# Coupling cycles: the product on VectorE across partition halves, without exchange DMAs

## The chip, the cores and the metric

The kernel runs on one core of a Trainium2 chip. The metric is the device time of one execution in microseconds, and the time of the kernel before is the median of three runs. The profile is of one execution of its own, whose time stands beside its span below.

## The reference, cut to what matters

Two layers: each is a layernorm, an attention branch `s`, a gate `g = silu(ffn(xn))` and `x = x + s * g`. The change lies in the second layer's ffn, a coupling of 8 chunks of 512 tokens (channels on the partitions here), three cycles long:

```python
def _twist(x):
    o_r, o_i, p_r, p_i = jnp.split(x, 4, axis=-1)
    return jnp.concatenate([p_r, -p_i, -o_r, o_i], axis=-1)
...
out = x
for _ in range(NUM_CYCLES):                      # 3
    tf = _coupling_net(out, ...)                 # 128 -> 128 -> 64 -> 32 -> 1, gelu, sigmoid
    combined = 0.7 * gf + 0.3 * tf
    coupling = BASE_COUPLING + adaptive_range * (combined - 0.5) * 2.0
    out = out + coupling * _twist(out)
return out
```

The twist swaps the two halves of the 128 channels and gives two of the four quarters a minus sign.

## The kernel before, in words

`build_program` runs three stages one after the other: the first layer's attention, its routed experts, and `second_layer`, in which everything here happens. `second_layer` has a part for each engine, and each part is a fixed list of instructions, ordered by the Python loops and held together by semaphores. It has two phases.

**The coupling cycles.** There are ALL = 24 steps n, which are 3 cycles of B = 8 chunks; chunk t = n % 8 is a tile of 128 channels by 512 tokens. `now(n)` (L1472) is the tile that step n reads: a piece of xnT in the first cycle, a piece of `out` (the trace calls it coupled) afterwards. TensorE and ScalarE take four steps as a slot (`for k in range(SLOTS + 1)`, L1744 and L1894): `layer1` to `layer4` are matmuls (L1698, L1704, L1712, L1721) and gelu or tanh (L1861, L1866, L1871, L1878), interleaved so that layer 4 of one slot runs while layer 1 of the next does. Slot k = 6 is the drain, without a new layer 1. VectorE takes the steps in pairs (L2065): `couple(n)` (L2051) makes the coupling with the signs in its scalars, `product(n)` (L2058) multiplies it by the twisted tile, `update(n)` (L2063) adds it to the tile for even n, and GpSimd's `update` (L1550) does so for odd n. Layer 1 of step n + 8 waits for that update.

The twisted tile comes from SP: `swap(n)` (L1507) waits for the update of step n - 8 (in the first cycle for the tile itself) and copies both halves of the partitions crosswise into `swapped`, which is the tile s_tok, by two DMAs (L1513, L1514). The product waits for both (`swap_in`).

**Early work for the second phase** is woven in. `q_k_early(c)` on TensorE (L1591) makes one of four projections of batches 0 and 1, ScalarE reads it (L1809), VectorE casts it to bf16 (`cast`, L1953), and GpSimd splits off two more bf16 parts (`split_one`, three instructions at L1541, L1542 and L1545). The table `EARLY` (L1470) says which c = 0 to 7 goes to which slot. SP's `stack` (L1491) then copies the parts into q_stack and k_stack (L1500), 12 DMAs for each half of a batch; those of batch 0 are issued between the swaps, one pair a step.

**The main passes.** `main` runs for 8 batches: scores (L1609), squares on ScalarE (L1821), masks on VectorE (L1961), weighing (av, L1620), gather and projection. Before the first, `values(0, 0)` (L1595) projects the values of batch 0 on TensorE; VectorE reads them (`read_v`, L1970 to L1972) after two masks, and the first av waits for that. All tiles of the cycles and of the passes that share memory have one name in the trace, a_late.

Of the kernel before, what the change touches and what calls it, by code (L numbers as in the profile page):

```python
# [12 lines left out]
ALU = mybir.AluOpType  # L13
# [3 lines left out]
P = 128  # L17
C = 128
B, T = 8, 512
# [10 lines left out]
PAIRS = ((0, 0), (0, 1), (1, 0), (1, 1), (0, 2), (2, 0))  # L30
# [21 lines left out]
def wait(engine, semaphore, count):  # L52

    if isinstance(count, int) and count <= 0:
        return
    engine.wait_ge(semaphore, count)


def shape_constants():

    ident = np.eye(P, dtype=np.float32)

    tri = np.triu(np.ones((P, P), np.float32))
    ones = np.ones((P, P), np.float32)

    sel = np.zeros((P, 2, NCOMP), np.float32)
    for g in range(NG):
        for j in range(GH):
            h, at = GH * g + j, STRIP * j + (DH + 1) * (g % 2)
            for d in range(DH):  # L70
                sel[at + d, g // 2, h * DH + d] = 1.0
            sel[at + DH, g // 2, C + h] = 1.0

    pairs = np.zeros((P, 2, NCOMP), np.float32)
    for j in range(GH):
        for c in range(NG):
            h, at = GH * j + c, STRIP * j + (DH + 1) * (c % 2)
            for d in range(DH):
                pairs[at + d, c // 2, h * DH + d] = 1.0
            pairs[at + DH, c // 2, C + h] = 1.0  # L80

    sign = np.ones((P, 1), np.float32)
    sign[C // 4:3 * C // 4] = -1.0

    lower = np.zeros((P, EXPERTS * EXPERTS), np.float32)
    lower[:] = np.tril(np.ones((EXPERTS, EXPERTS), np.float32), -1).ravel()

    steps = np.zeros((P, EXPERTS + MOST + ROOM), np.float32)
    steps[:] = np.concatenate([EXPERTS - np.arange(EXPERTS), UNIT * np.arange(MOST), np.arange(ROOM)])

    pad = np.zeros((P, PADS, ROW), np.float32)
    pad[:, :, IDCOL] = (TOPK * TOKENS + P * np.arange(PADS)[None, :] + np.arange(P)[:, None]).astype(np.int32).view(np.float32)
    return np.concatenate([ident, tri, ones, sel.reshape(P, -1), sign, lower, steps, pairs.reshape(P, -1), pad.reshape(P, -1)], axis=1)
# [1297 lines left out]
def second_layer(nc, io, S):  # L1391
# [3 lines left out]
    GROUP = 4  # L1395
# [3 lines left out]
    with ExitStack() as ctx:  # L1399
# [3 lines left out]
        def sem(name):  # L1403
            return ctx.enter_context(nc.semaphore("a1_" + name))
# [30 lines left out]
        xnT, mean_var, out, W = S["xnT"], S["mean_var"], S["out"], S["net"]  # L1435
        bias = W["bias"]
        xc = S["s"]
        swapped = xc[:, :, :].rearrange("p (b t) c -> p b (t c)", b=B)
        half = sb("half", [P, 5])
        means, context = sb("means", [C, B]), sb("context", [C, B])  # L1440
        g1, g2, gt, base = sb("g1", [P, B]), sb("g2", [P, B]), sb("gt", [P, B]), sb("base", [P, B])
# [18 lines left out]
        ROOTED = 1  # L1460
        mm = [sem(f"mm{i}") for i in range(4)]
        lay = [sem(f"layer{i}") for i in range(4)]
        swap_in = [sem(f"swap_in{i}") for i in range(GROUP)]
        coupled, delta_done = sem("coupled"), sem("delta_done")
        updated = [sem("updated_even"), sem("updated_odd")]
        bank = S["bank"]
        B1, B2, B3, B4, G1, G2, G3, AR = range(8)
        block = ctx.enter_context(nc.Block())
        STACK = 16 * 2 * len(PAIRS)
        EARLY = ((0, 1), (2,), (3,), (), (4,), (5,), (6, 7))  # L1470

        def now(n):  # L1472

            t = n % B
            if n < B:
                return xnT[:, T * t:T * (t + 1)]
            return out[t // GROUP][:, t % GROUP, :]

        def wait_now(engine, n):
            if n < B:  # L1480
                wait(engine, stored, n + 1)
            else:
                wait(engine, updated[n % 2], (n - B) // 2 + 1)
# [5 lines left out]
        @block.sync  # L1489
        def _(sp):  # L1490
            def stack(b, par, half, rows=range(len(PAIRS))):  # L1491
                done = stack_b if half else stack_a
                wait(sp, done, STACK * b)
                wait(sp, split, 4 * b + 2 + 2 * half)
                wait(sp, s_mm, 64 * (b - 2) + 32 * (half + 1))
                heads = slice(8 * half, 8 * half + 8)
                for n in rows:
                    for op, (dst, part) in enumerate(((qs, PAIRS[n][0]), (ks, PAIRS[n][1]))):

                        sp.dma_start(dst[par][DQ1 * n:DQ1 * (n + 1), heads, :], parts[2 * half + op][:, part, :]).then_inc(done, 16)  # L1500

            def store(b):
                wait(sp, so_out, 16 * b)
                wait(sp, so_done, b + 1)
                sp.dma_start(io["out"][b].rearrange("(t p) c -> p t c", p=P), so[:, :, :]).then_inc(so_out, 16)

            def swap(n):  # L1507
                t = n % B
                wait_now(sp, n)
                if n < B:  # L1510
                    wait(sp, turned, n + 1)
                wait(sp, delta_done, n - GROUP + 1)
                sp.dma_start(swapped[0:D2, t, :], now(n)[D2:C, :]).then_inc(swap_in[n % GROUP], 16)  # L1513
                sp.dma_start(swapped[D2:C, t, :], now(n)[0:D2, :]).then_inc(swap_in[n % GROUP], 16)  # L1514

            for n in range(ALL):
                swap(n)
                if B <= n < B + 2 * len(PAIRS):
                    half, row = divmod(n - B, len(PAIRS))
                    stack(0, 0, half, (row,))  # L1520
            stack(1, 1, 0)
            stack(1, 1, 1)
            for i in range(B):
                if i + 2 < B:
                    stack(i + 2, i % 2, 0)
                if i >= 1:
                    store(i - 1)
                if i + 2 < B:
                    stack(i + 2, i % 2, 1)
            store(B - 1)  # L1530
            sp.wait_ge(so_out, 16 * B)
# [51 lines left out]
        def _(pe):  # L1583
# [9 lines left out]
            def values(b, par):  # L1593
                for t in range(TT):
                    last = pe.matmul(misc[:, t * P:(t + 1) * P], S["xnT"][:, T * b + t * P:T * b + (t + 1) * P], S["wv1T"],  # L1595
                                     start=True, stop=True)
                last.then_inc(v_mm, 1)
# [109 lines left out]
            def layer3(k):  # L1707
                wait(pe, lay[1], 2 * k + 2)
                wait(pe, lay[2], k)
                for i in range(GROUP):  # L1710
                    at = slice(D2 * (i % 2), D2 * (i % 2 + 1))
                    last = pe.matmul(quad[D3 * i:D3 * (i + 1), 1, :], W["w3"][at, :], h2[(2 * k + i // 2) % 4][at, :],  # L1712
                                     start=True, stop=True, skip_group_check=True)
                last.then_inc(mm[2], 1)
# [29 lines left out]
            for k in range(SLOTS + 1):  # L1744
                n = GROUP * k
                more = k < SLOTS
                if more:
                    layer1(n)
                if k == 0:
                    turn_x(2)  # L1750
                    q_k_early(0)
                if k == 1:
                    context_net(0)
                if k >= 1:
                    layer3(k - 1)
                if more:
                    layer1(n + 1)
                if k == 0:
                    turn_x(3)
                if k == 1:  # L1760
                    context_net(1)
                if k >= 1:
                    layer4(n - GROUP)
                    layer4(n - GROUP + 1)
                if k == 1:
                    context_net(2)
                if more:
                    layer2(2 * k)
                    if k >= 1:
                        for c in EARLY[k]:  # L1770
                            q_k_early(c)
                    layer1(n + 2)
                    if k == 0:
                        turn_x(4)
                        q_k_early(1)
                    layer1(n + 3)
                    if k == 0:
                        turn_x(5)
                if k >= 1:
                    layer4(n - GROUP + 2)  # L1780
                    layer4(n - GROUP + 3)
                if more:
                    layer2(2 * k + 1)
                if k == 0:
                    turn_x(6)
                    turn_x(7)
                if not more:
                    for c in EARLY[k]:
                        q_k_early(c)

            wait(pe, lay[0], ALL)
            values(0, 0)
            for i in range(B):
                main(i, i % 2, i)
            weigh(B - 1, 1, STEPS - 2)
# [151 lines left out]
        def _(dve):  # L1947
# [103 lines left out]
                dve.tensor_scalar(coup[n % 2], tf[n % 2], half[:, 2:3], base[:, t:t + 1], ALU.mult, ALU.add).then_inc(coupled, 1)  # L2051

            def product(n):
                t = n % B
                wait(dve, coupled, n + 1)
                dve.wait_ge(swap_in[n % GROUP], 32 * (n // GROUP + 1))
                wait(dve, updated[n % 2], n // 2)
                dve.tensor_tensor(delta[n % 2], coup[n % 2], swapped[:, t, :], ALU.mult).then_inc(delta_done, 1)  # L2058

            def update(n):  # L2060
                wait(dve, delta_done, n + 1)
# [40 lines left out]
```

## Time and profile before

| | |
|---|---|
| median of 3 runs | 995.34 us (990.94 to 995.45) |
| profiled execution, time | 994.88 us |
| profiled execution, span | 993.0 us |
| mean granted TensorE clock | 0.957 of full speed |
| PE, DVE, ACT, POOL busy in the span | 91%, 70%, 64%, 36% |

PE is TensorE, DVE VectorE, ACT ScalarE, POOL GpSimd, SPq the instructions by which SP issues DMAs. The cycles lie between about 628 and 719 us of the span, and the eight passes behind them. An average over the span says little about a stretch of 90 us, so the windows, the chain of waits and the timeline of that stretch are what is read here. In the timeline, "x2" merges two instructions of a kind in a row: the time is from the start of the first to the end of the last.

### The profile page before, as it was taken

What the parts mean: (1) busy time and instruction counts of PE and PEld (TensorE: products, weight loads), DVE (VectorE), ACT (ScalarE), POOL (GpSimd) and SP (SyncE); (2) the same over time, 40 slices, a digit from 0 to 9 for tenths busy, and PEclk for the clock granted to TensorE, in tenths of its full rate; (3) what the DMA queues carried; (4) which work ended last, traced back from release to release, by engine and by line L of the source; (5) the groups of instructions that cost most, each with busy time, mean ns of one, the idle gap of its engine ahead of it and who ended that gap; (6) DMA issues with size and microseconds to landing.
All of it is one profiled execution on the core that took longest, in us unless ns stands there. A gap on an engine that the chain in (4) does not pass through costs nothing. (4 is left out here: it accounts for less than half of the span.)

```text
span 993.0 us, 18406 instructions
## 1 busy us (share of the span) xinstructions
PE 902.0 (91%) x6682; PEld 462.3 (47%) x6682; DVE 697.6 (70%) x1064; ACT 634.9 (64%) x1378; POOL 358.5 (36%) x343
## 2 busy tenths in 40 slices
PE   4699999999999999989999989799679999999996
PEld 2233444344444444448888877322233444434443
DVE  7779899998989999603333358786857667766644
ACT  4458677778787878843333223576467778787774
POOL 4021010224343332005566631464645446645200
PEclk9579799999999999999999999999789999999999
DMA  7732526050504000027777461159997999999700
GB/s 224 252 149 88 211 71 234 25 188 22 177 24 175 27 24 23 2 56 215 216 214 212 147 194 64 42 101 143 148 106 74 101 114 103 104 103 113 83 11 22
DMA packets 80958, 114.31 MB, mean 115 GB/s; under 512 B 12930, under 2 KB 57988, under 8 KB 78436
## 3 DMA queue, kind: packets, MB, share of 16 engines
q1 hardware_dynamic: 73668, 94.87, 48.6%
q0 software_dynamic: 6352, 17.86, 5.2%
q8 instruction: 53, 0.87, 0.4%
q14 instruction: 37, 0.30, 0.1%
q10 hardware_dynamic: 848, 0.40, 0.1%
HBM read 56.00 MB, written 33.57 MB: 90 GB/s over the span
## 5 line engine op out<-in xcount | busy, mean ns | idle before, releaser
L916 DVE TENSOR_REDUCE a_nmax<-quad 128x2 f32<-128x1024 f32 x256 | 302.0, 1220 | 30.8 <-PE quad L527 28.7
L726 ACT ACTIVATE a_probs<-bank 128x512 f32<-128x512 f32 x339 | 190.8, 598 | 55.3 <-PE bank L544 35.0
L1821 ACT ACTIVATE a_late<-quad 128x256 f32<-128x256 f32 (+3 forms) x512 | 180.4, 463 | 39.8 <-PE quad L1609 39.1
L1961 DVE SCALAR_TENSOR_TENSOR a_late<-a_late,const 128x512 f32<-128x512 f32 x128 | 117.2, 923 | 74.1 <-ACT a_late L1821 73.6
L556 PE MATMUL av<-a_probs,a_va 128*32 128x256 f32 x2048 | 167.3, 399 | 0.9 <-ACT a_probs L726 0.6
L527 PE MATMUL quad<-k_stack,q_stack 24*128 24x512 f32 x512 | 132.5, 519 | 9.8 <-DVE a_nmax L916 5.4
L544 PE MATMUL bank<-q_stack,k_stack 26*128 26x512 f32 x339 | 136.9, 506 | 4.0 <-DMA q_stack<-a_nparts 2.5
L726 ACT ACTIVATE a_probs<-misc 128x512 f32<-128x512 f32 x173 | 103.4, 598 | 23.8 <-PE bank L544 17.5
L1238 POOL DMA_INDIRECT expert_rows<-m_ob,m_xr x78 | 75.4, 967 | 108.0 <-DVE m_ob L1348 81.6
L1609 PE MATMUL quad<-q_stack,k_stack 96*128 96x256 bf16 (+3 forms) x512 | 103.7, 303 | 7.8 <-ACT a_late L1821 4.0
L1620 PE MATMUL av<-a_late,a_va 128*32 128x512 f32 (+3 forms) x1024 | 97.0, 452 | 5.3 <-DVE a_late L1972 4.5
L440 POOL DMA_INDIRECT sorted_rows<-x_rows,a_slot x64 | 62.1, 971 | 104.1 <-PE av L556 101.7
L1341 DVE TENSOR_TENSOR m_hid<-m_act,quad 128x512 f32<-128x512 f32 x55 | 37.4, 684 | 85.1 <-PE quad L1269 74.8
L544 PEld LDWEIGHTS bank<-q_stack,k_stack 26*128 26x128 f32 x339 | 53.6, 185 | 74.8 <-issue 36.0
L544 PE MATMUL misc<-q_stack,k_stack 26*128 26x512 f32 x173 | 87.3, 505 | 0.0
L1609 PEld LDWEIGHTS quad<-q_stack,k_stack 96*128 96x128 bf16 x512 | 44.3, 97 | 86.8 <-ACT a_late L1821 62.9
L1541 POOL TENSOR_TENSOR a_rest<-a_full,a_parts 128x512 f32<-128x512 f32 x32 | 42.6, 1332 | 90.7 <-DVE a_parts L1953 89.8
L556 PEld LDWEIGHTS av<-a_probs,a_va 128*32 128x32 f32 x2048 | 40.8, 109 | 69.4 <-issue 44.6
L1313 ACT ACTIVATE m_act<-bank 128x512 f32<-128x512 f32 x55 | 32.8, 597 | 51.9 <-PE bank L1264 51.9
L527 PEld LDWEIGHTS quad<-k_stack,q_stack 24*128 24x128 f32 x512 | 49.1, 190 | 27.4 <-DVE a_nmax L916 23.6
L1308 ACT ACTIVATE m_xt<-quad 128x256 f32<-128x256 f32 x39 | 14.9, 383 | 66.7 <-PE quad L1250 66.7
L544 PEld LDWEIGHTS misc<-q_stack,k_stack 26*128 26x128 f32 x173 | 31.9, 185 | 32.1 <-issue 16.9
(280 smaller groups left out, 1374.9 us busy)
## 6 DMA issues: line engine op xcount, KB each, us to landing
m_wu<-packed_weights SPq DMA_DIRECT2D x39, 384.0 KB, 3.6
spread<-a_parts SPq DMA_DIRECT2D x48, 256.0 KB
q_stack<-a_parts SPq DMA_DIRECT2D x96, 128.0 KB, 7.3
k_stack<-a_parts SPq DMA_DIRECT2D x96, 128.0 KB, 7.7
q_stack<-spread SPq DMA_DIRECT2D x7, 1024.0 KB, 5.1
k_stack<-spread SPq DMA_DIRECT2D x7, 1024.0 KB, 7.4
sorted_rows<-in_shape_constants POOLq DMA_DIRECT2D x5, 1040.0 KB, 5.5
m_xr<-sorted_rows SPq DMA_DIRECT2D x39, 130.0 KB, 3.1
```

Source lines behind the costliest of these rows:

```text
L440: pool.indirect_dma_start(S["sorted"], bass.IndirectOffsetOnAxis(ap=slot[k][:, t:t + 1], axis=0), S["rows"][:, t, :], None).then_inc(done, 16)
L527: last = pe.matmul(row_slot(n)[:, k, :], qs[b % 4][at, c, qt * P:(qt + 1) * P].bitcast(F32R), ks[b % 4][at, c, :].bitcast(F32R), start=Tru ...
L544: pe.matmul(col_bank(n)[:, :], ks[b % 4][at, c, kt * P:(kt + 1) * P].bitcast(F32R), qs[b % 4][at, c, :].bitcast(F32R), start=True, stop=Tr ...
L556: last = pe.matmul(av[STRIP * j:STRIP * (j + 1), at], va[b % 2][:, kt, GH * j + c, :], probs[:, (GH * s + j) % 8, at], start=(kt == 0 and ...
L726: act.activation(probs[:, (GH * s + j) % 8, :], col_bank(n)[:, :], ACT.Exp, scale=scale).then_inc(col_free, 1)
L916: dve.tensor_reduce(nmax[quad % 2][:, at:at + 2 * TT:TT], row_slot(n)[:, :, :], AX_X, ALU.max, negate=True)\
L1238: pool.indirect_dma_start(S["outcome"], bass.IndirectOffsetOnAxis(ap=to, axis=0), ob[u % NX][:, k, :], None).then_inc(returned[u % NX], 16)
L1541: pool.tensor_tensor(r[:, :], f[:, :], pt[:, 0, :], ALU.subtract).then_inc(rested, 1)
L1609: pe.matmul(quad[:, n % 4, kt * P:T], ks[par][:, h, kt * P:(kt + 1) * P], qs[par][:, h, kt * P:T], start=True, stop=True).then_inc(s_mm, 1)
L1620: last = pe.matmul(av[STRIP * j:STRIP * (j + 1), kt * P:T], va[par][:, kt, GH * g + j, :], probs[:, (64 * b + 4 * t + j) % 12, kt * P:T], ...
L1821: act.activation(probs[:, (64 * b + n) % 12, kt * P:T], quad[:, n % 4, kt * P:T], ACT.Square, bias=1.0, scale=0.25)\
L1961: dve.scalar_tensor_tensor(out=blocks, in0=blocks, scalar=1.0, in1=S["tri"][:, None, :].broadcast_to([P, GH, P]), op0=ALU.add, op1=ALU.mul ...
```

## The change

The two DMAs of each step are gone. The product reads the coupling and the tile from one half of the partitions and writes the other half of delta, in two instructions, one for each direction. As the coupling now lies on the partition of the source, the sign constant is turned round. SP's queue keeps only the stacks: both halves of batch 0, then those of batch 1. `EARLY` puts one projection into each slot from 1 to 6, and the values' projection moves in front of layer 4 in the drain.

```diff
-    sign = np.ones((P, 1), np.float32)
-    sign[C // 4:3 * C // 4] = -1.0
+    sign = -np.ones((P, 1), np.float32)
+    sign[C // 4:3 * C // 4] = 1.0
...
-        EARLY = ((0, 1), (2,), (3,), (), (4,), (5,), (6, 7))
+        EARLY = ((0, 1), (2,), (3,), (4,), (5,), (6,), (7,))
...
-            def swap(n):
-                t = n % B
-                wait_now(sp, n)
-                if n < B:
-                    wait(sp, turned, n + 1)
-                wait(sp, delta_done, n - GROUP + 1)
-                sp.dma_start(swapped[0:D2, t, :], now(n)[D2:C, :]).then_inc(swap_in[n % GROUP], 16)
-                sp.dma_start(swapped[D2:C, t, :], now(n)[0:D2, :]).then_inc(swap_in[n % GROUP], 16)
-
-            for n in range(ALL):
-                swap(n)
-                if B <= n < B + 2 * len(PAIRS):
-                    half, row = divmod(n - B, len(PAIRS))
-                    stack(0, 0, half, (row,))
+            stack(0, 0, 0)
+            stack(0, 0, 1)
             stack(1, 1, 0)
             stack(1, 1, 1)
...
                 if k >= 1:
                     layer3(k - 1)
+                if not more:
+                    wait(pe, lay[0], ALL)
+                    values(0, 0)
...
-            wait(pe, lay[0], ALL)
-            values(0, 0)
             for i in range(B):
                 main(i, i % 2, i)
...
             def product(n):
-                t = n % B
                 wait(dve, coupled, n + 1)
-                dve.wait_ge(swap_in[n % GROUP], 32 * (n // GROUP + 1))
+                wait_now(dve, n)
                 wait(dve, updated[n % 2], n // 2)
-                dve.tensor_tensor(delta[n % 2], coup[n % 2], swapped[:, t, :], ALU.mult).then_inc(delta_done, 1)
+                for to, of in ((slice(0, D2), slice(D2, C)), (slice(D2, C), slice(0, D2))):
+                    last = dve.tensor_tensor(delta[n % 2][to, :], coup[n % 2][of, :], now(n)[of, :], ALU.mult)
+                last.then_inc(delta_done, 1)
```

VectorE, from step 8 (the second cycle) to step 13, before. a_late holds tf, the coupling and delta, s_tok the twisted tile, coupled the tile itself, and the cast makes a part of an early projection:

```order
L2051 TENSOR_SCALAR a_late<-a_late,a_half,a_base 128x512 x2
L2058 TENSOR_TENSOR a_late<-a_late,s_tok 128x512 x2
L2063 TENSOR_TENSOR coupled<-coupled,a_late 128x512
L2051 TENSOR_SCALAR a_late<-a_late,a_half,a_base 128x512 x2
L2058 TENSOR_TENSOR a_late<-a_late,s_tok 128x512 x2
L2063 TENSOR_TENSOR coupled<-coupled,a_late 128x512
L2051 TENSOR_SCALAR a_late<-a_late,a_half,a_base 128x512 x2
```

The same steps on VectorE after the change, whose lines are numbered 13 lower there:

```order
L2038 TENSOR_SCALAR a_late<-a_late,a_half,a_base 128x512 x2
L2045 TENSOR_TENSOR a_late<-a_late,coupled 64x512 x4
L2051 TENSOR_TENSOR coupled<-coupled,a_late 128x512
L1940 CAST a_parts<-a_full 128x512
L2038 TENSOR_SCALAR a_late<-a_late,a_half,a_base 128x512 x2
L2045 TENSOR_TENSOR a_late<-a_late,coupled 64x512 x4
L2051 TENSOR_TENSOR coupled<-coupled,a_late 128x512
```

Two products of 128 partitions became four of 64, and a cast came in behind the first update of this slot, which had none.

TensorE in the drain, before: layer 3 of the last slot, its four layers 4, two early projections, the values and the first scores.

```order
L1712 MATMUL quad<-a_late,net_w 32x512 x4
L1721 MATMUL quad<-a_late,net_w 128x512 x4
L1591 MATMUL misc<-xnT,w1T 128x512 x2
L1595 MATMUL bank<-w1T,xnT 128x128 x4
L1609 MATMUL quad<-q_stack,k_stack 128x512 x4
```

And after:

```order
L1698 MATMUL quad<-a_late,net_w 32x512 x4
L1581 MATMUL bank<-w1T,xnT 128x128 x4
L1707 MATMUL quad<-a_late,net_w 128x512 x4
L1577 MATMUL misc<-xnT,w1T 128x512
L1595 MATMUL quad<-q_stack,k_stack 128x512 x4
```

The values stand between layer 3 and layer 4 now, and one projection is left in the drain.

## Rows read from the trace of the kernel before

**Rows 1.** Windows: stretch, us, busy (count) of PE, PEld, DVE, ACT, POOL, PEclk, DMA, GB/s.
```profile
650.00:660.00 10.00, 10.00 (x35) 2.79 (x34) 9.32 (x11) 7.71 (x13) 7.68 (x5) 1.00 0.46 107
690.00:695.00 5.00, 4.01 (x11) 1.09 (x12) 3.85 (x5) 2.45 (x5) 1.64 (x1) 1.00 1.10 141
695.00:700.00 5.00, 2.98 (x16) 0.52 (x12) 2.48 (x3) 2.27 (x4) 1.64 (x1) 1.00 1.14 153
700.00:705.00 5.00, 3.40 (x5) 1.13 (x5) 3.48 (x4) 1.37 (x2) 4.09 (x3) 0.52 1.12 127
```

**Rows 2.** Chain of waits, from 600 us: start, length, what the chain went through.
```profile
685.38 12.07 DMA s_tok<-coupled
...
698.79 10.41 DMA s_tok<-coupled
...
722.95 1.93 PE av L1620 x8
```

**Rows 3.** Timeline, opening of the cycles: start, us, engine, line, idle before.
```profile
647.97 0.29 DVE L2044 TENSOR_SCALAR a_base<-a_gt,a_half 128x8 f32<-128x8 f32 x1 [4.74 <-ACT a_gt L1888]
...
648.29 1.00 DVE L2051 TENSOR_SCALAR a_late<-a_late,a_half,a_base 128x512 f32<-128x512 f32 x2
...
650.58 2.00 POOL L1550 TENSOR_TENSOR coupled<-xnT,a_late 128x512 f32<-128x512 f32 x1 [6.52 <-DVE a_late L2058]
```

**Rows 4.** Timeline, one group of two iterations, VectorE and GpSimd.
```profile
652.53 1.35 POOL L1541 TENSOR_TENSOR a_rest<-a_full,a_parts 128x512 f32<-128x512 f32 x1
...
654.08 3.20 DVE L2058 TENSOR_TENSOR a_late<-a_late,s_tok 128x512 f32<-128x512 f32 x2
...
655.32 1.42 POOL L1545 TENSOR_TENSOR a_parts<-a_rest,a_parts 128x512 bf16<-128x512 f32 x1
...
657.36 1.67 POOL L1550 TENSOR_TENSOR coupled<-xnT,a_late 128x512 f32<-128x512 f32 x1 [0.63 <-DVE a_late L2058]
...
659.69 1.28 DVE L2058 TENSOR_TENSOR a_late<-a_late,s_tok 128x512 f32<-128x512 f32 x2
...
660.90 0.68 DVE L2063 TENSOR_TENSOR coupled<-xnT,a_late 128x512 f32<-128x512 f32 x1
...
661.05 2.00 POOL L1550 TENSOR_TENSOR coupled<-xnT,a_late 128x512 f32<-128x512 f32 x1 [2.02 <-DVE a_late L2058]
```

**Rows 5.** Timeline, products behind exchange DMAs, and the update 21 of GpSimd.
```profile
682.78 0.69 DVE L2058 TENSOR_TENSOR a_late<-a_late,s_tok 128x512 f32<-128x512 f32 x1 [2.58 <-DMA s_tok<-coupled]
...
697.52 0.69 DVE L2058 TENSOR_TENSOR a_late<-a_late,s_tok 128x512 f32<-128x512 f32 x1 [2.90 <-DMA s_tok<-coupled]
...
705.98 0.69 DVE L2058 TENSOR_TENSOR a_late<-a_late,s_tok 128x512 f32<-128x512 f32 x1 [2.45 <-DMA s_tok<-coupled]
...
710.41 1.98 POOL L1550 TENSOR_TENSOR coupled<-coupled,a_late 128x512 f32<-128x512 f32 x1 [2.02 <-DVE a_late L2058]
```

**Rows 6.** Groups by shape, VectorE: busy us, mean ns of one, idle before.
```profile
L928 DVE TENSOR_TENSOR a_nparts<-quad,a_nparts 16x128 fp32r<-16x128 f32 x32 | 8.9, 278 | 1.1
...
L1985 DVE TENSOR_TENSOR a_late<-bank,a_rden 128x256 f32<-128x256 f32 x8 | 3.4, 425 | 0.3
```

**Rows 7.** Timeline, the end of the cycles and the first av.
```profile
717.17 1.64 POOL L1550 TENSOR_TENSOR coupled<-coupled,a_late 128x512 f32<-128x512 f32 x1 [0.63 <-DVE a_late L2058]
...
717.62 1.49 DVE L1953 CAST a_parts<-a_full 128x512 bf16<-128x512 f32 x1
...
719.03 2.24 DVE L1961 SCALAR_TENSOR_TENSOR a_late<-a_late,const 128x512 f32<-128x512 f32 x2
...
722.12 0.68 DVE L1972 COPY a_late<-bank 128x512 f32<-128x512 f32 x1
...
722.95 1.93 PE L1620 MATMUL av<-a_late,a_va 128*32 128x512 f32 x8 [4.54 <-DVE a_late L1972]
```

**Rows 8.** Timeline, the values' matmuls and one stack issue.
```profile
707.94 0.59 SPq L1500 DMA_DIRECT2D q_stack<-a_parts  x1
...
712.50 1.71 PE L1595 MATMUL bank<-w1T,xnT 128*128 128x128 f32 x8
```

More of the change, by code:

```diff
@@ L1437, in second_layer @@
         xc = S["s"]
-        swapped = xc[:, :, :].rearrange("p (b t) c -> p b (t c)", b=B)
         half = sb("half", [P, 5])
@@ L1462, in second_layer @@
         lay = [sem(f"layer{i}") for i in range(4)]
-        swap_in = [sem(f"swap_in{i}") for i in range(GROUP)]
         coupled, delta_done = sem("coupled"), sem("delta_done")
```

## The prediction

> **What bounds the kernel now.** The change lies in one stretch, the coupling cycles of the second layer, so I read its windows first. From 650 to 660 us TensorE is busy 10.00 of 10 us, VectorE 9.32 and GpSimd 7.68; from 695 to 700 us they have only 2.98, 2.48 and 1.64 of 5, and in the next 5 us TensorE's granted clock is 0.52, its lower level of 1.2 GHz for nearly all of it [rows 1]. So the first half of the cycles is full and the second half has holes. The chain of waits says what the holes are: pieces of 12.07 and 10.41 us that end with an exchange DMA into s_tok, and from 722.95 us TensorE's av matmuls, which go on to the end of the kernel [rows 2]. What moves the start of that av work moves the end.
>
> The timeline of the full half shows more than "VectorE is busy". GpSimd's update of 650.58 could start only when VectorE's update and cast were over, and lasts 2.00 us for it; the two products of 654.08 take 3.20 us while GpSimd's three split instructions run, but 1.28 us at 659.69 when GpSimd has nothing to do [rows 3, 4]. They take turns: one SBUF-to-SBUF instruction of VectorE, then one of GpSimd. Each pair of chunks (n, n+1) is an **iteration** of couple, couple, product, product, update on VectorE and one update on GpSimd; two iterations are a group, with one split and one cast in it. From the end of GpSimd's update at 652.58 (650.58 + 2.00) to that at 659.03 (657.36 + 1.67) the iteration with the split takes 6.45 us, and from there to 663.05 (661.05 + 2.00) the other takes 4.02: a group of **10.47 us** [rows 3, 4]. VectorE has next to no idle time in it that GpSimd does not fill. It is bound by the two in turn, and TensorE, with about 10 us of work [rows 1], is just covered.
>
> **What is removed.** 48 DMAs and the wait of each product on them. VectorE sat idle for them by name for 2.58, 2.90 and 2.45 us, before the products of 682.78, 697.52 and 705.98 [rows 5]. The whole loss is read from the groups: GpSimd's update 21 ends at 712.39 (710.41 + 1.98), five groups after 652.58. Five undisturbed groups would be 52.35 us, and they took 59.81: **7.46 us** to gain. That is an upper end, since the group without a split could have been shorter than 10.47, and now it gets a split too.
>
> **What is added.** Each product becomes two instructions of 64 partitions: 24 more. What is one worth? No row has 64 partitions, but a tensor_tensor of 16x128 takes 278 ns and one of 128x256 takes 425 ns; with 0.68 us for 128x512 the three lie on one line in columns, about 1 ns each, and 16 partitions against 128 do not show [rows 4, 6]. So half the partitions cost a full instruction. Back to back, starts are 0.605 us apart ((660.90 - 659.69) / 2), though each lasts 0.68: the next one starts while the last one ends [rows 4]. That overlap is shown only for instructions that start at the same partition. The new ones read from 64 and write to 0, then the reverse, and the update behind them goes back to 0. So the price of one lies between 0.605 and 0.71, the latter being the duration and the 0.03 us of gap that stand where VectorE waits for its own result (648.26 to 648.29) [rows 3]. I take 0.68, no overlap and no gap, for the four products and the update.
>
> The Trainium skill, VectorE: DVE Perf Modes, section "Two Vector instructions with no wait between them", speaks against the change here: an instruction whose first input or whose output starts in another 32-partition quadrant than those of the instruction before it is held until all earlier ones have finished. By that rule the sum below is 1004.3 us or more; without it, at 0.605, it would be 1000.7, the first rival. No row of this trace holds such a pair.
>
> An iteration without a split then grows by 5 x 0.68 - 3 x 0.605 = 1.59 us. In one with a split two of the products start behind a GpSimd instruction anyway, so their lost overlap costs nothing: 1.59 - 2 x 0.075 = 1.44. Six of each: 9.54 + 8.64 = **18.2 us**. GpSimd's work stays the same and takes its turns as before, so nothing of this is hidden: the group goes to 10.47 + 3.03 = 13.5 us, and TensorE, with its 10 us, waits for VectorE. The layers' path from an update to the tanh of the next cycle has two iterations of time, which grow with the rest.
>
> **What is moved.** Casts and splits go one to a group, so chunk 7's cast no longer stands behind the last update. Behind GpSimd's last update (717.17 + 1.64 = 718.81) TensorE's av starts 4.14 us later, since VectorE does a cast, two masks of 2.24 us against GpSimd's split, and the copies of the values [rows 7]. Without cast and split: a mask behind GpSimd's update 0.55, as the products of 654.08 have it behind a split instruction, another 0.60, the memsets and copies 1.53 (721.27 to 722.80) and 0.15 to the matmul: 2.83. **1.3 us** less [rows 4, 7]. The values' matmuls in the drain come while TensorE waits for tanh and layer 3, and cost nothing; if the cover were gone they would cost at most the 1.71 us that they take now [rows 8]. Their read-out stays behind the second mask. On SP's queue the stacks now wait for the splits alone, with no swap between them: 24 issues of 0.6 us [rows 8], each dozen done long before the scores or the casts need it. The new waits of the product, on the chunk's own last update, are for one eight chunks back; nobody queues behind them for long.
>
> **Sum**, against the profiled execution's own 994.88 us (span 993.0, the rest lies around it): 994.88 + 18.2 - 7.46 - 1.3 = 1004.3. The median of the runs shown is 0.46 above that execution, so I forecast **1004.5 us**, 0.9% slower. Differences within 0.5% (990.4 to 1000.3) are about what a measurement of this kernel cannot tell from no change.
>
> **Rivals.**
> 1. The overlap stays, 0.605 an instruction: 12 x 1.21 = 14.5 added, 994.88 + 14.5 - 7.5 - 1.3 = 1000.7. For it: every back-to-back pair in these rows overlaps. Against it: none of them changes its partitions. 22%, about half of it within 0.5%.
> 2. Faster. The place is the product. If 64 partitions cost half of 128, or if they left GpSimd free to run beside them, two halves would cost what one product did, nothing is added, and 7.46 + 1.3 come off: 986.1. It decides at 8.76 / 24 = 0.36 us an added instruction; below that the change gains. Against it: 16 partitions cost what 128 do [rows 6]. 8%.
> 3. TensorE's clock. It now has 10 us of work in 13.5 and stands still for 1 to 2 us in every iteration. In this trace it stayed at the upper level through 690 to 695 us with 4.01 of 5 us busy, and after 695 to 700 us with 2.98 it stood at 0.52 [rows 1]. If it falls again and again, 5 us at the lower level do 2.5 us less work, of which the group's idle 3.5 us take up most; I estimate one us a group from that, and a longer path through the layers: about 1010. The Trainium skill, TensorE: Matmul & The Clock Gate, Part 1: The HAM clock gate, has the lower level as the default and activity as what releases it. 15%.
> 4. The cycles get longer, but the masks, gates and stacks of the first main pass make up for half of it, or the holes were worth more than the groups show: 994 to 1000. For it: the first pass has waits of its own. Against it: the chain is av and scores there, with no DMA that would come earlier. 10%.
> My forecast has the remaining 45%.
>
> **Numbers.** The forecast's own bounds are 1002 to 1007 (0.67 to 0.71 an instruction). With rivals 1 and 3 the range is 998 to 1010, which leaves out rival 2 and half of 4. Slower by over 0.5%: 45 + 15 + 11 and a little of rival 4, 73%. Within 0.5%: 11 + 7, 18%. Faster by over 0.5%: rival 2 and a rest, 9%.
>
> **What would show it.** Right: 48 products of 64x512 at 0.67 to 0.72 us, or about 1.6 behind a split; starts 0.68 apart, not 0.60; groups of 13 to 14 us between every second GpSimd update, all alike; VectorE hardly idle from 648 us to its last update, which comes about 10 us later than 717.7; no DMA in the chain there; av less than 3 us behind GpSimd's last update. Wrong: products of 0.4 us or less, GpSimd's splits and updates at 1.16 us beside them, or groups of 10 to 11 us with TensorE full (rival 2); starts 0.60 apart (rival 1); a granted clock near 0.5 in stretches before 700 us (rival 3).

## The result, and the profile of the changed kernel

| | before | after |
|---|---|---|
| median, 10 runs each, same chip | 994.84 us | 1006.8 us (1003.81 to 1008.03) |
| ratio, 95% interval | | 1.0121 [1.0099, 1.0143] |
| profiled execution: time, span | 994.88, 993.0 us | 1007.66, 1005.7 us |
| cycles: from the end of a_base (648.26 us before, 650.61 after) to the end of the last update | 70.56 us | 83.48 us |
| last update to the first av matmul | 4.14 us | 2.83 us |
| first av matmul to the end | 270.1 us | 268.8 us |

The kernel is 1.2% slower: the forecast was 1004.5, its range 998 to 1010. The spans differ by 12.7 us: 12.9 in the cycles, -1.3 in front of av, and two differences that are no part of the change. The cycles begin 2.4 us later and the time from av to the end is 1.3 us shorter, but in the profiles of all kernels of this study the cycles began between 640.9 and 652.5 us and the rest took 267.9 to 270.6, whatever was edited.

The windows of the changed kernel (stretch, us, busy (count) of PE, PEld, DVE, ACT, POOL, PEclk, DMA, GB/s): the opening, one whole group, and three pieces.

```profile
650.00:660.00 10.00, 9.46 (x34) 2.61 (x33) 9.48 (x13) 7.15 (x13) 4.92 (x4) 1.00 1.17 110
677.20:691.10 13.90, 11.92 (x34) 3.17 (x34) 13.65 (x16) 7.71 (x12) 7.69 (x6) 0.88 1.04 99
690.00:695.00 5.00, 3.52 (x4) 0.94 (x4) 4.88 (x8) 0.84 (x2) 1.77 (x1) 0.67 0.01 1
705.00:710.00 5.00, 4.66 (x8) 1.42 (x8) 4.89 (x7) 1.37 (x2) 1.41 (x1) 0.66 1.18 118
725.00:735.00 10.00, 2.44 (x6) 0.62 (x5) 9.88 (x10) 3.50 (x9) 6.54 (x5) 0.50 0.35 50
```

The holes of [rows 1] are gone: VectorE is busy 13.65 of 13.90 us. TensorE, which had been full, is not, and its granted clock falls to 0.5 to 0.7 in pieces. The chain of waits (start, us, what) no longer holds a DMA in this stretch, where [rows 2] had two pieces of over 10 us; it goes through VectorE's couplings, products and masks up to av:

```profile
684.33 1.84 DVE a_late L2038 x2
686.19 1.52 DVE a_late L2045
687.73 1.56 DVE a_late L2045
...
736.92 1.94 PE av L1606 x8
```

The timeline of the changed kernel, VectorE and GpSimd, shows a group of two iterations to set beside [rows 4] (the product is now L2045, the coupling L2038, the updates L2051 and L1536, the cast L1940, the split L1527 to L1531).

```profile
650.32 0.29 DVE L2031 TENSOR_SCALAR a_base<-a_gt,a_half 128x8 f32<-128x8 f32 x1 [4.74 <-ACT a_gt L1875]
...
676.85 0.69 DVE L2051 TENSOR_TENSOR coupled<-xnT,a_late 128x512 f32<-128x512 f32 x1
676.90 1.80 POOL L1536 TENSOR_TENSOR coupled<-xnT,a_late 128x512 f32<-128x512 f32 x1 [2.04 <-DVE a_late L2045]
677.46 1.98 DVE L2038 TENSOR_SCALAR a_late<-a_late,a_half,a_base 128x512 f32<-128x512 f32 x2
679.47 2.80 DVE L2045 TENSOR_TENSOR a_late<-a_late,coupled 64x512 f32<-64x512 f32 x4
682.30 0.69 DVE L2051 TENSOR_TENSOR coupled<-coupled,a_late 128x512 f32<-128x512 f32 x1
682.35 1.77 POOL L1536 TENSOR_TENSOR coupled<-coupled,a_late 128x512 f32<-128x512 f32 x1 [3.65 <-DVE a_late L2045]
682.91 1.49 DVE L1940 CAST a_parts<-a_full 128x512 bf16<-128x512 f32 x1
684.33 1.83 DVE L2038 TENSOR_SCALAR a_late<-a_late,a_half,a_base 128x512 f32<-128x512 f32 x2
684.49 1.39 POOL L1527 TENSOR_TENSOR a_rest<-a_full,a_parts 128x512 f32<-128x512 f32 x1 [0.37 <-DVE a_parts L1940]
686.19 4.51 DVE L2045 TENSOR_TENSOR a_late<-a_late,coupled 64x512 f32<-64x512 f32 x4
690.74 0.69 DVE L2051 TENSOR_TENSOR coupled<-coupled,a_late 128x512 f32<-128x512 f32 x1
690.79 1.77 POOL L1536 TENSOR_TENSOR coupled<-coupled,a_late 128x512 f32<-128x512 f32 x1 [2.04 <-DVE a_late L2045]
```

From one VectorE update to the next: 5.45 us without a split (676.85 to 682.30), 8.44 with one (to 690.74), together 13.89. Read the four products of 679.47: the update behind them starts 2.83 us after the first of them, so a product costs **0.7075 us**, where products and updates of before start 0.605 apart [rows 4]. Each 64-partition product lasts 0.69 us, as long as a 128-partition one, and starts only when the one before it is over. The groups, read between every second end of GpSimd's updates, are 13.84 to 13.89 us long, all five; before they were 10.47, 10.13, 12.01, 14.74 and 12.46.

The view of the product's line (smallest, median and largest duration in ns, first and last start in us):

```profile
L2045 DVE TENSOR_TENSOR a_late<-a_late,coupled x32: 684/687/1556, 679.5 to 731.6; 64x512 f32<-64x512 f32 x32
L2045 DVE TENSOR_TENSOR a_late<-a_late,xnT x16: 684/687/1555, 651.7 to 676.1; 64x512 f32<-64x512 f32 x16
```

The end of the cycles in the timeline, VectorE and GpSimd, to set beside [rows 7]:

```profile
732.33 1.76 POOL L1536 TENSOR_TENSOR coupled<-coupled,a_late 128x512 f32<-128x512 f32 x1 [2.04 <-DVE a_late L2045]
732.89 2.35 DVE L1948 SCALAR_TENSOR_TENSOR a_late<-a_late,const 128x512 f32<-128x512 f32 x2
736.10 0.68 DVE L1959 COPY a_late<-bank 128x512 f32<-128x512 f32 x1
```

All 48 products are there, and those beside a split last 1.53 to 1.56 us. GpSimd's last update ends at 734.09 and av starts at 736.92.

### The profile page after: what moved, and what is told of

It reads as the page before. It is cut to its first block and busy times, and to the rows that moved or that the text cites. A ratio compares the mean times of both kernels' runs of the same rounds, so it can differ in the third digit from the quotient of the medians.

```text
span 1005.7 us, 18358 instructions
## 1 busy us (share of the span) xinstructions
PE 906.4 (90%) x6682; PEld 461.2 (46%) x6682; DVE 720.8 (72%) x1088; ACT 635.0 (63%) x1378; POOL 358.0 (36%) x343
## 5 line engine op out<-in xcount | busy, mean ns | idle before, releaser
L1606 PE MATMUL av<-a_late,a_va 128*32 128x512 f32 (+3 forms) x1024 | 96.5, 450 | 10.3 <-DVE a_late L1959 9.5
L1527 POOL TENSOR_TENSOR a_rest<-a_full,a_parts 128x512 f32<-128x512 f32 x32 | 42.4, 1324 | 92.4 <-DVE a_parts L1940 91.7
```

The source lines that it names most:

```text
L1527: pool.tensor_tensor(r[:, :], f[:, :], pt[:, 0, :], ALU.subtract).then_inc(rested, 1)
L1606: last = pe.matmul(av[STRIP * j:STRIP * (j + 1), kt * P:T], va[par][:, kt, GH * g + j, :], probs[:, (64 * b + 4 * t + j) % 12, kt * P:T], ...
```

## The experiments

The theory (T1): VectorE and GpSimd take turns on what they read and write, so the sum of VectorE's instructions and of GpSimd's splits and updates sets a group; an added 64-partition product costs a whole instruction, and about a tenth of a microsecond more, because it does not start before the one ahead of it has ended (0.7075 us against 0.605). Rivals: a half product is cheap and something else holds the group (the path through TensorE and ScalarE, its clock); or the loss is in what was moved and not in the products.

All ratios are to the kernel before, measured along with it on the same chip. "Group" is the usual group with a split in it; cycles and groups are from one profile of each kernel.

| kernel | median us | ratio [interval] | cycles | group |
|---|---|---|---|---|
| before | 993.6 to 996.6 | 1 | 70.56 | 10.47 |
| after | 1006.8 | 1.0121 [1.0099, 1.0143] | 83.48 | 13.86 |
| 1: one product of 128 partitions | 985.48 | 0.9893 [0.9863, 0.9923] | 63.25 | 10.44 |
| 2: two products of 128 partitions | 999.76 | 1.0032 [1.0011, 1.0053] | 77.40 | 12.85 |
| 3: products in pairs | 1004.33 | 1.0087 [1.0053, 1.0121] | 83.03 | 13.80 |
| 4: old places of the early work | 1006.02 | 1.0107 [1.0077, 1.0137] | 82.02 | 13.85 |
| 5: pairs, later wait | 1005.22 | 1.0105 [1.0066, 1.0143] | 81.45 | 13.52 |
| 6: all updates on VectorE | 1003.40 | 1.0084 [1.0056, 1.0113] | 78.33 | 13.03 |
| 7: before, all updates on VectorE | 995.28 | 0.9992 [0.9970, 1.0013] | 69.36 | 9.84 |
| 8: 5 and 6, splits on VectorE, coupling on ScalarE | 993.38 | 0.9979 [0.9955, 1.0003] | 70.96 | 11.34 |
| 9: no coupling instruction, splits on VectorE | 987.89 | 0.9944 [0.9925, 0.9963] | 66.94 | 11.10 |
| 10: as 9, splits on GpSimd | 990.88 | 0.9977 [0.9953, 1.0000] | 69.48 | 11.58 |
| 11: values behind the cycles | 1004.46 | 1.0105 [1.0074, 1.0136] | 83.43 | 13.85 |

**1 and 2. What the DMAs cost, and what a half product costs.** Experiment 1 has one product of 128 partitions; experiment 2 has two, both from partition 0 to partition 0. Both leave out the exchange of the halves, so they do not compute the kernel's result, and both keep all else of the changed kernel. The diff shown is that of experiment 1.

```diff
-                for to, of in ((slice(0, D2), slice(D2, C)), (slice(D2, C), slice(0, D2))):
-                    last = dve.tensor_tensor(delta[n % 2][to, :], coup[n % 2][of, :], now(n)[of, :], ALU.mult)
-                last.then_inc(delta_done, 1)
+                dve.tensor_tensor(delta[n % 2], coup[n % 2], now(n), ALU.mult).then_inc(delta_done, 1)
```

> Each product of the changed kernel is one instruction of 128 partitions again, from the tile itself; the twist (the exchange of the halves) is left out, so nothing is exchanged at all. If the loss is the added instructions, a group falls from 13.86 us to about 10.5 (TensorE's 10 us is then the next bound), six groups give back 20 us, and the time is about 986 us, 0.991 of the kernel before. If the loss came from the moved casts and splits, from the stacks or from TensorE's clock, the groups stay above 12.5 us and the time above 1000 us.

> Each product is two instructions of 128 partitions from partition 0 to partition 0 (one into a spare tile, one into delta); the exchange of the halves is left out. As many instructions as in the changed kernel, twice the partitions, no change of partition. If the price is the instruction plus a hold at each change of the start partition, starts are 0.605 us apart, a group is about 12.8 us and the time 1001 us. If the price goes by partitions, it is slower than the changed kernel, over 1015 us. If the change of partitions costs nothing, it is the same as the changed kernel, 1007 us.

Measured 985.48 and 999.76. The cycles of experiment 1 are 7.3 us shorter than before, where I had 7.46: that is what taking out the DMAs gave, net of the new table `EARLY`, which experiment 1 has too. Its timeline on VectorE has two products and the update 0.60 us apart, as before:

```profile
679.16 1.28 DVE L2044 TENSOR_TENSOR a_late<-a_late,coupled 128x512 f32<-128x512 f32 x2
680.36 0.68 DVE L2049 TENSOR_TENSOR coupled<-coupled,a_late 128x512 f32<-128x512 f32 x1
```

Experiment 2 adds 24 full products and 14.15 us, 0.59 each. Its timeline on VectorE:

```profile
686.28 0.68 DVE L2045 TENSOR_TENSOR a_late<-a_late,coupled 128x512 f32<-128x512 f32 x1
686.88 0.68 DVE L2045 TENSOR_TENSOR s_tok<-a_late,coupled 128x512 f32<-128x512 f32 x1
687.48 0.68 DVE L2045 TENSOR_TENSOR a_late<-a_late,coupled 128x512 f32<-128x512 f32 x1
688.08 0.68 DVE L2051 TENSOR_TENSOR coupled<-coupled,a_late 128x512 f32<-128x512 f32 x1
```

They start 0.60 apart and last as long as the halves of the changed kernel. So a 64-partition product costs no less than a 128-partition one, which rules out the cheap half product. From here to the changed kernel it is 6.1 us, or 1.0 us a group, with as many instructions; what is left for it is the change of partitions, which 3 and 5 test.

**3 and 5. The hold alone.** The two products that read one half stand together, then the two that read the other. In 3 the waits of both steps stand ahead of the first product; in 5 each stands ahead of its own. The diff shown is that of 5.

```diff
+            def products(n):
                 for to, of in ((slice(0, D2), slice(D2, C)), (slice(D2, C), slice(0, D2))):
-                    last = dve.tensor_tensor(delta[n % 2][to, :], coup[n % 2][of, :], now(n)[of, :], ALU.mult)
+                    for m in (n, n + 1):
+                        if of.start:
+                            wait(dve, coupled, m + 1)
...
+                        last = dve.tensor_tensor(delta[m % 2][to, :], coup[m % 2][of, :], now(m)[of, :], ALU.mult)
```

> The four half products of an iteration in another order: both chunks in one direction, then both in the other. All are still there and all cross. If only a change of the start partition against the instruction ahead is held, three of the five instructions are held instead of five, a held start costs 0.11 us, and 12 iterations save 2.0 to 2.6 us: 1004.5 us. If every crossing instruction is held whatever came before it, nothing changes: 1006.8 us.

> The paired order again, but each first half product waits for its own chunk's coupling alone, so the first of the four no longer waits for the coupling instruction just ahead of it (0.30 us of gap in every iteration of the run before). If holds follow the change of start partition, the second of each pair starts 0.61 us behind the first, two held starts of 0.09 us fewer in each iteration: groups of 13.5 us instead of 13.85, cycles 2 us shorter, 1004.7 us. If the order of the halves does not matter, groups stay at 13.85.

The timelines on VectorE, of 3 and then of 5:

```profile
678.73 2.60 DVE L2047 TENSOR_TENSOR a_late<-a_late,coupled 64x512 f32<-64x512 f32 x4 [0.30 <-DVE a_late L2038]
681.36 0.69 DVE L2054 TENSOR_TENSOR coupled<-coupled,a_late 128x512 f32<-128x512 f32 x1
```

```profile
676.97 2.60 DVE L2047 TENSOR_TENSOR a_late<-a_late,coupled 64x512 f32<-64x512 f32 x4
679.60 0.69 DVE L2054 TENSOR_TENSOR coupled<-coupled,a_late 128x512 f32<-128x512 f32 x1
```

Four products take 2.63 us instead of 2.83: the second of a pair starts while the first still runs. In 3 the first product waits 0.30 us for the coupling just ahead of it, which eats the gain. So 1004.33 lies at the 1004.5 that I expected by chance: the group is 13.80, and the cycles are only 0.45 us shorter. In 5 that wait is gone, and the group falls to 13.52, as expected. The times of 3 and 5 cannot tell this from the changed kernel; the groups do. The Trainium skill, VectorE: DVE Perf Modes, section "Two Vector instructions with no wait between them", states when an instruction is held until all earlier ones have finished: when its input or its output starts in another quadrant (a group of 32 partitions) than that of the one before. The traces agree, at 0.7075 us from start to start in the changed kernel against 0.60 in experiment 2.

**4 and 11. What was moved.** 4 puts the table `EARLY` back, 11 the projection of the values.

```diff
-        EARLY = ((0, 1), (2,), (3,), (4,), (5,), (6,), (7,))
+        EARLY = ((0, 1), (2,), (3,), (), (4,), (5,), (6, 7))
```

```diff
-                if not more:
-                    wait(pe, lay[0], ALL)
-                    values(0, 0)
...
+            wait(pe, lay[0], ALL)
+            values(0, 0)
             for i in range(B):
                 main(i, i % 2, i)
```

> The changed kernel with the table of early projections of the kernel before: no projection in slot 3, two in the drain, the last cast and split behind the last update again. If VectorE and GpSimd take turns and nothing else bounds a group, the group without split falls from 13.9 to about 10.3 us, the cycles end 3.5 us earlier, and the cast and split behind them cost 1.3 us again: 1004.6 us. If the spread of the splits was a gain of its own, it is slower: 1008 us or more.

> The changed kernel with the projection of the first sequence's values back behind the cycles' last layers in TensorE's program, the one part of the change not undone so far. If that part is worth nothing, 1006.8 us within 0.3%; rival: it is worth up to 2 us either way, since its matmuls stand ahead of the last iterations' fourth layers in TensorE's queue.

With the old table av starts 4.13 us behind the last update instead of 2.83, so the new one is worth 1.3 us there, but the cycles are 1.5 us shorter: together nothing. My expectation of this group was wrong. The group without a split took 12.48 us, not 10.3, as VectorE waited for tanh (timeline on VectorE):

```profile
680.02 1.13 DVE L2038 TENSOR_SCALAR a_late<-a_late,a_half,a_base 128x512 f32<-128x512 f32 x2 [1.17 <-ACT a_late L1865]
...
686.65 1.12 DVE L2038 TENSOR_SCALAR a_late<-a_late,a_half,a_base 128x512 f32<-128x512 f32 x2 [1.95 <-ACT a_late L1865]
```

The window of 4 around the first of them, behind the one ahead of it:

```profile
670.00:675.00 5.00, 1.81 (x4) 0.79 (x3) 4.92 (x6) 1.16 (x3) 2.51 (x2) 0.70 0.62 91
675.00:680.00 5.00, 5.00 (x9) 1.14 (x9) 3.73 (x6) 2.07 (x4) 1.77 (x1) 0.50 1.18 109
```

TensorE had been busy 1.81 us of the 5 before that window and ran at the lower level (1.2 GHz) in it. The two iterations without a split took 5.85 and 6.63 us, where others without one in this kernel took 5.43, so the waits cost 1.6 us net. Experiment 1 has groups of 10.4 to 10.6 us with TensorE busy 5.00 of 5 us at a clock of 1.00 (660 to 665 us), so TensorE's work alone does not need 12.48. That points to the clock as the cause, but no run changes the clock alone, and it is not shown. The groups of 13.86 us in the changed kernel hid the fall. In 11 cycles and group are those of the changed kernel, and the ratio lies in its interval: the place of the values is worth nothing that shows.

**6 and 7. The turns.** GpSimd's 12 updates go to VectorE, the fuller engine, in the changed kernel (6) and in the kernel before (7).

```diff
-                    if k >= 1:
-                        update(GROUP * (k - 1) + 2 * i + 1)
...
                 update(n)
+                update(n + 1)
```

> The changed kernel with GpSimd's twelve updates on VectorE, behind its own. If the two engines take turns on a resource, GpSimd's 1.14 us in each iteration become 0.61 on VectorE, and a coupling that hid 0.17 behind it is exposed: 0.37 to 0.54 us an iteration, 12 iterations, 1000.3 to 1002.4 us although VectorE, the busier engine, gets more work. If the engines work side by side, VectorE's chain grows by 12 x 0.61 and the time is 1014 us.

> The kernel before with the same move of the twelve updates to VectorE; exchange DMAs stay. By turn-taking the two undisturbed groups go from 10.47 to about 10.0, where TensorE bounds them; the groups that wait for DMAs keep their length. 1 to 2 us faster than the kernel before. If the engines work side by side it is 3 us slower or more.

The cycles of 6 are 5.15 us shorter although VectorE got more work. The median says it less sharply: 1003.40 is 1 us above what I expected, and the intervals of its ratio and of the changed kernel's overlap. Running side by side, at 1014 us, is excluded all the same. The timeline of 6, then that of 7:

```profile
685.66 1.29 DVE L2049 TENSOR_TENSOR coupled<-coupled,a_late 128x512 f32<-128x512 f32 x2
686.87 1.00 DVE L2036 TENSOR_SCALAR a_late<-a_late,a_half,a_base 128x512 f32<-128x512 f32 x2
```

```profile
683.80 0.69 DVE L2056 TENSOR_TENSOR a_late<-a_late,s_tok 128x512 f32<-128x512 f32 x1 [3.25 <-DMA s_tok<-coupled]
684.41 1.29 DVE L2061 TENSOR_TENSOR coupled<-coupled,a_late 128x512 f32<-128x512 f32 x2
```

An update on VectorE costs it some 0.61 us; on GpSimd it makes two couplings of VectorE beside it last 1.98 us (677.46 above) instead of 1.00 (686.87). That is the turn: the two engines do not run freely side by side. The Trainium skill, SBUF — State Buffer, section "Who interferes with whom", states that these two engines share a port pair, and that the one that issues first can hold it for a whole instruction while the other is blocked. The traces agree, with 1.98 us against 1.00. In 7 the first two groups fall to 9.84, but the products then wait up to 3.25 us for the exchange DMAs, and groups of 13.42 and 14.97 us give most of it back: no difference in the time.

**8, 9 and 10. Without the turns.** 8 puts updates and the splits of later iterations on VectorE, takes the order of 5, and moves the coupling to ScalarE. 9 has no coupling instruction: (a * tanh + b) * x is taken as a * (tanh + b / a) * x, with the factor a in the update, so it needs an adaptive range other than zero. In all three tanh gets four result tiles instead of two. 10 is 9 with the splits left on GpSimd. 9 and 10 also have the values behind the cycles, as 11.

```diff
+                        last = dve.scalar_tensor_tensor(out=delta[m % 2][to, :], in0=tf[m % 4][of, :], scalar=base[of, t:t + 1], in1=now(m)[of, :],
+                                                        op0=ALU.add, op1=ALU.mult)
...
-                dve.tensor_tensor(out[t // GROUP][:, t % GROUP, :], now(n), delta[n % 2], ALU.add).then_inc(updated[0], 1)
+                dve.scalar_tensor_tensor(out=out[t // GROUP][:, t % GROUP, :], in0=delta[n % 2], scalar=half[:, 2:3], in1=now(n),
+                                         op0=ALU.mult, op1=ALU.add).then_inc(updated[n % 2], 1)
```

> The changed kernel with all work off the shared turns that can go: both updates and the splits of projections 2 to 7 on VectorE, the half products in paired order, and the coupling (a scale and a bias) on ScalarE behind the tanh. VectorE's group is then eight half products, four updates, a cast and three split instructions: about 10.4 us instead of 13.85. If VectorE and GpSimd were the bound, six groups save 20 us: 987 us. If the path through TensorE and ScalarE bounds a group at 12.5 us, as in the group without a split of the run with the old table, it saves 8 us: 998 us.

> The changed kernel without a coupling instruction on any engine: the half product is one instruction (tanh plus a number of its partition, times the tile), the update is delta times a constant plus the tile; both updates of every pair and the splits of iterations 2 to 7 on VectorE (as before, one stays on GpSimd at most), products in pairs of the same half, the values' projection behind the cycles again. If turns with GpSimd and the number of VectorE's instructions set the changed kernel's time, a group costs 10.3 to 10.6 us, the cycles about 63 us, and the kernel about 986 us (0.991 of the kernel before). Rival: the path through TensorE and ScalarE from one update to the next binds at about 11.3 us a group as in the run with the coupling on ScalarE; then about 993 us.

> The same as the kernel without a coupling instruction, with the splits of the query and key tiles left on GpSimd where the changed kernel has them. If VectorE and GpSimd take turns, a group costs 11.3 to 11.6 us and the kernel takes about 992 us; if they run side by side, 10.0 to 10.3 us a group and 984 to 986 us.

8 came in between its two figures. Its groups are 11.3 us, and VectorE is not full in them: it waits 0.56 to 0.92 us a group for ScalarE's coupling between 660 and 700 us, so there the path that ends with ScalarE's coupling binds, and not VectorE. The last group took 14.11; the timeline there, PE and VectorE, and then its window:

```profile
706.77 2.07 PE L1583 MATMUL bank<-w1T,xnT 128*128 128x128 f32 x8
...
712.88 2.69 DVE L2065 TENSOR_TENSOR a_late<-a_late,coupled 64x512 f32<-64x512 f32 x4 [3.69 <-ACT a_late L1874]
```

```profile
705.00:710.00 5.00, 5.00 (x20) 2.39 (x20) 4.11 (x7) 0.69 (x1) 0.00 (x0) 0.50 0.82 77
```

The values' matmuls took 2.07 us at the lower clock, just ahead of the last iterations' layers in TensorE's queue, and there VectorE had no work to cover that. So the place of the values, worth nothing in the changed kernel, may cost something in a tighter one; it was not undone in 8 alone, and clock and place are not told apart there.

9 took 987.89, not 986, and its groups 11.10, not 10.3 to 10.6. Its timeline on VectorE:

```profile
675.10 0.69 DVE L2043 TENSOR_TENSOR a_parts<-a_rest,a_parts 128x512 bf16<-128x512 f32 x1 [0.46 <-DVE a_parts L2040]
675.82 2.84 DVE L2053 SCALAR_TENSOR_TENSOR a_late<-a_late,a_base,coupled 64x512 f32<-64x512 f32 x4
678.69 1.42 DVE L2061 SCALAR_TENSOR_TENSOR coupled<-a_late,a_half,coupled 128x512 f32<-128x512 f32 x2
680.14 2.84 DVE L2053 SCALAR_TENSOR_TENSOR a_late<-a_late,a_base,coupled 64x512 f32<-64x512 f32 x4
```

VectorE has no gap but those before the last split instruction (0.10 us, one of 0.46), so the path through the layers does not bind here; what I had too small is the instruction with a scalar: 0.75 us long, four products in 2.87 us where 5 has 2.63. 10 came where the turns put it, 11.58 a group and 990.88 us, and is 9 but for the splits: leaving three instructions a group to GpSimd costs 0.5 us a group more than doing them on VectorE. VectorE and GpSimd in 10:

```profile
668.71 5.45 DVE L2042 SCALAR_TENSOR_TENSOR a_late<-a_late,a_base,coupled 64x512 f32<-64x512 f32 x4
668.76 1.72 POOL L1529 TENSOR_TENSOR a_rest<-a_full,a_parts 128x512 f32<-128x512 f32 x1 [6.73 <-DVE a_parts L1939]
```

Four products beside the split take 5.45 us, 2.84 alone. Experiment 9 is faster than both kernels, 0.56% below the kernel before. It changes several things at once, so that the 0.56% is not put down to any one of them.

## Why the prediction held, and where it was off

- **The bound.** VectorE and GpSimd in turn set the group: shown by 6, and by 10 beside 9. One reading behind it was loose: GpSimd's update of 650.58 does not start behind VectorE's update and cast, its record begins while VectorE's update still runs. What shows the turn there is its length, 2.00 us with a cast beside it and 1.67 without ([rows 4], 657.36).
- **What is removed, 7.46 us.** Experiment 1 measures 7.3, net of the split that one more group got. Right in size.
- **What is added, 18.2 us.** This term was mis-sized: from experiment 1 to the changed kernel the cycles grow by 20.2 us, 0.84 for each of the 24 added instructions, where I had 0.76. That half the partitions cost a full instruction, and that the overlap is lost, was right (2, 5), so rivals 1 and 2 are out. The sizes, from the starts in the traces: without a split an iteration grows by 1.76 us, not 1.59. Its products cost 0.7075, not 0.68, which is 0.11 more; the first of them is held behind the coupling as well, which I had not counted, 0.12 (it starts 0.57 us behind the start of the second coupling, 0.45 before); and the update starts the next instruction 0.61 us later, not 0.68, which gives 0.07 back. With a split it grows by 1.64, not 1.44: the products as I had them (1.42), the held first product 0.11, and 0.11 because the cast now ends behind GpSimd's update. Together 13.86 us a group where I had 13.5, and 12.9 us of cycles net where I had 10.8.
- **The tail, -1.3 us.** 2.83 us behind the last update, as forecast. Experiment 4 shows both sides: the table that gives this takes 1.5 us in the cycles, since a group that had no split now has one. I had named that as an upper end, and did not take it off.
- **Moved at no cost.** The values: right (11). The order of SP's queue was not undone by itself; experiment 1, which has that queue too, leaves no loss for it.
- **Rival 3, TensorE's clock.** It did fall, to 0.67, 0.66 and 0.50 in the windows above; the first of them, from 690 to 695 us, comes near the sign that I had named for this rival. But it cost the changed kernel nothing: the groups stayed at 13.84 to 13.89 us, and VectorE had no idle time in which it waited. In 4 VectorE did wait, 1.17 and 1.95 us, in the one group without a split.
- **Rival 4, a shorter first pass.** From av to the end it took 268.8 us, inside the 267.9 to 270.6 of all kernels: nothing of it shows.
- **The sum.** Its own terms with the 0.46 us on top give 1004.8, not the 1004.5 that I wrote; the difference is small beside the 2 us of the mis-sized term.
- **Signs that missed.** Starts of 0.68 (they are 0.7075), and a last update 10 us later (15.3, of which 2.4 lie ahead of the cycles).

Sum by measured terms: +20.2 - 7.3 - 1.3 = 11.6 us; the medians differ by 12.0.

## What to carry to other kernels

A transfer that looks free to remove is worth only the idle time that ends with it: here 7.3 us, while the instructions that replaced it went onto the engine pair that set the pace and cost 20.2. Before you split an instruction by partitions, price it by its columns and by whether its neighbours start at the same partition. Where two engines take turns, count the sum of both, and try giving the work of the slower one to the faster one, even if that one is the fuller: here 12 updates moved so took 5.15 us off the cycles.

## What the runs showed that was not expected

- Moving 12 updates from GpSimd to the fuller VectorE shortened the changed kernel's cycles by 5.15 us (6).
- A product that waits for the result of the instruction just ahead of it starts 0.30 us after that one's end (3), ten times the 0.03 us of [rows 3]. No run shows why the two differ.
- A fall of the clock need not cost anything: the group from 677.20 to 691.10 had a granted clock of 0.88 on average and was as long as the others, while the group of 12.48 us had 3.1 us of waits for tanh, with the clock at 0.50 to 0.77 between 675 and 685 us (4).
